# One routed tile fewer, scatter-adds that no longer queue behind empty tiles, and a rebuilt opening of the attention between two expert mixtures

## What was changed

There are 71 tiles instead of 72. There are 256 spare rows, and even and odd tiles use different halves of them; an add waits for the one before it only if the experts differ and its own tile holds rows. Between the first mixture and attention SP, ACT, DVE and PE wait only for the last product of PE, and POOL, with ACT ahead of the load of the first rows, waits for the adds. That load is issued by ACT after two weight chunks; DVE works on moments and normalisation between the chunks. The eight steps of turning and projection before the first batch get PSUM banks of their own for the first six of them. Projections go by half (q and k of heads 0 to 7, then of heads 8 to 15), and each half is stored and loaded back by itself. PE does twelve products of zeros once the first rows have come.

```diff
-NS = N * TOPK // P + E
+NS = N * TOPK // P + E - 1
-ROWS = N + P
+ROWS = N + 2 * P
...
     def wait_added(self, eng):
 
         for p in range(2):
-            eng.wait_ge(self.added[p], 16 * (NS // 2))
+            eng.wait_ge(self.added[p], 16 * ((NS + 1 - p) // 2))
...
-        do(dve.scalar_tensor_tensor(out=m.same[:, 0:NS - 1], in0=m.wsel[:, 0:NS - 1], scalar=float(E - 1),
-                                    in1=m.wsel[:, 1:NS], op0=ALU.min, op1=ALU.is_equal))
-        dve.wait_ge(self.landed_counted, 1)
+        do(dve.tensor_tensor(m.same[:, 0:NS - 1], m.wsel[:, 0:NS - 1], m.wsel[:, 1:NS], ALU.is_equal))
+        do(dve.scalar_tensor_tensor(out=m.same[:, 0:NS - 1], in0=m.wsel[:, 1:NS], scalar=float(E),
+                                    in1=m.same[:, 0:NS - 1], op0=ALU.is_equal, op1=ALU.max))
+        dve.wait_ge(self.landed_counted, 2)
...
 def before_batches():
-    return [("load", 1), ("weights", 0), ("moments", 1), ("norm", 1), *[("turn_x", 1, k) for k in range(KC)],
-            *[("qk", 1, w, t) for w in range(2) for t in range(2)], *[("v", 1, i, 0) for i in range(TB - 1)]]
+    return [("weights", 0, 4), ("moments", 1), ("weights", 4, 6), ("norm", 1), ("weights", 6, W_CHUNKS),
+            *[("turn_x", 1, k) for k in range(KC)], *[("qk", 1, w, t) for t in range(2) for w in range(2)],
+            *[("v", 1, i, 0) for i in range(TB - 1)]]
...
+    ALONE = KC + 4
+
+    def home(self, b, n):
+
+        return self.c.bank[n if isinstance(b, int) and b < 0 and n < self.ALONE else 7]
...
     def act_weights(self, act):
         for n in range(W_CHUNKS):
+            if n == 2:
+                self.mixture.wait_added(act)
+                self.load_x(act, -1)
...
-        def load_rows(b):
-            for t in range(2):
-                sp.wait_ge(self.staged_out[t], 96 * (b + 2))
-            for g in range(NG):
+        def load_rows(b, t):
+            for w in range(2):
+                sp.wait_ge(self.staged_out[w][t], 48 * (b + 2))
+                sp.sem_inc(self.c.waited, 1)
+            for g in range(t * NG // 2, (t + 1) * NG // 2):
...
-                    store_rows(w, t)
-                    if w == 1 and t == 1:
-                        load_rows(b)
+                    store_rows(b, w, t)
+                    if w == 1:
+                        load_rows(b, t)
...
-        pe.wait_ge(self.w_lo, W_CHUNKS)
         pe.wait_ge(self.const, self.CONSTS)
+        pe.wait_ge(self.x_in, 16)
+        for _ in range(12):
+            nc.tensor.matmul(c.bank[6], c.zeros[:], c.zeros[:].unsqueeze(1).to_broadcast([P, TB, P]), start=True, stop=True)
...
-            after_first(sp)
+            first.wait_tiles(sp)
             attention.sync_weights(sp)
```

More of the change, by code:

```diff
@@ L43 @@
 ROUND = 6
-assert (NS - 6) % ROUND == 0 and ROUND % XG == 0
+assert (NS - 5) % ROUND == 0 and ROUND % XG == 0
 STAGED = 3
@@ L108, in __init__ @@
         self.token = sb("token", [P, NT], F32)
-        self.spare_row = sb("spare_row", [P, 1], F32)
         self.zero_row = sb("zero_row", [P, XW], F32)
@@ L123, in __init__ @@
         self.waited = sem("waited")
-    CONSTS = 13
+    CONSTS = 12
     def sync(self, sp):
@@ L148, in pool @@
         c.did(pool.iota(self.token[:], pattern=[[P, NT]], base=-MIDDLE, channel_multiplier=1,
-                        allow_small_or_imprecise_dtypes=True))
-        c.did(pool.iota(self.spare_row[:], pattern=[[1, 1]], base=N - MIDDLE, channel_multiplier=1,
                         allow_small_or_imprecise_dtypes=True))
@@ L189, in __init__ @@
         self.ids = sb("ids", [P, NS], I32)
-        self.landed = sb("landed", [P, NS], I32)
+        self.landed = sb("landed", [P, NS + 1], I32)
         self.expert_of = sb("expert_of", [P, NS, E], F32)
@@ L227, in __init__ @@
             self.same = sb("same", [P, NS], F32)
+            self.spare = sb("spare", [P, NS + 1], F32)
             self.wsel = sb("wsel", [P, NS], F32)
@@ L309, in sync @@
         sp.wait_ge(c.const, c.CONSTS)
-        sp.dma_start(self.xf_d[SPARE:ROWS, :], c.zero_row[:]).then_inc(self.comb_stored, 16)
+        sp.dma_start(self.xf_d[SPARE:ROWS, :].rearrange("(b p) c -> p b c", p=P),
+                     c.zero_row[:].unsqueeze(1).to_broadcast([P, 2, XW])).then_inc(self.comb_stored, 16)
         for sum_d in self.sums:
-            sp.dma_start(sum_d[SPARE:ROWS, :], c.zero_row[:, 0:C]).then_inc(self.sum_started, 16)
+            sp.dma_start(sum_d[SPARE:ROWS, :].rearrange("(b p) c -> p b c", p=P),
+                         c.zero_row[:, 0:C].unsqueeze(1).to_broadcast([P, 2, C])).then_inc(self.sum_started, 16)
         rows = self.xf_d[0:N, :].rearrange("(t p) c -> p t c", p=P)
@@ L388, in low_parts @@
                     .then_inc(self.lo_done, 1)
-        pool.iota(m.landed[:], pattern=[[16, NS // 2], [0, 2]], base=16, channel_multiplier=0)\
+        pool.iota(m.landed[:], pattern=[[16, (NS + 1) // 2], [0, 2]], base=16, channel_multiplier=0)\
             .then_inc(self.landed_counted, 1)
+        pool.iota(m.spare[:], pattern=[[0, (NS + 1) // 2], [P, 2]], base=N - MIDDLE, channel_multiplier=1,
+                  allow_small_or_imprecise_dtypes=True).then_inc(self.landed_counted, 1)
         done = 0
@@ L423, in add @@
             elif len(self.sums) == 1:
-                landed = pool.value_load(m.landed[0:1, j - 1:j], min_val=16, max_val=16 * (NS // 2))
+                landed = pool.value_load(m.landed[0:1, j - 1:j], min_val=16, max_val=16 * ((NS + 1) // 2))
                 pool.wait_ge(self.added[1 - j % 2], landed)
@@ L438, in pool, with wait_tiles @@
                 add(j - LAG)
+    def wait_tiles(self, eng):
+        eng.wait_ge(self.y_done, NS)
     def wait_added(self, eng):
         for p in range(2):
-            eng.wait_ge(self.added[p], 16 * (NS // 2))
+            eng.wait_ge(self.added[p], 16 * ((NS + 1 - p) // 2))
     def vector(self, dve):
@@ L574, in route @@
         dve.wait_ge(self.ids_done, 1)
-        do(dve.tensor_scalar(m.wsel[:], bank[3][:, 0:NS], 0.0, c.spare_row[:, 0:1], ALU.is_equal, ALU.mult))
+        do(dve.scalar_tensor_tensor(out=m.wsel[:], in0=bank[3][:, 0:NS], scalar=0.0, in1=m.spare[:, 0:NS],
+                                    op0=ALU.is_equal, op1=ALU.mult))
         dve.scalar_tensor_tensor(out=m.ids[:], in0=bank[3][:, 0:NS], scalar=float(MIDDLE), in1=m.wsel[:],
@@ L637, in rounds @@
             body(0, j, (j >= 0, j >= 1, True, j >= 2))
-        with eng.Fori(0, (NS - 6) // ROUND) as n:
+        with eng.Fori(0, (NS - 5) // ROUND) as n:
             for r in range(4, 4 + ROUND):
                 body(n, r, (True, True, True, True))
-        for j in range(NS - 2, NS + 2):
+        for j in range(NS - 1, NS + 2):
             body(0, j, (j < NS, j <= NS, j + 1 < NS, True))
@@ L782, in steps_of_batch @@
         places[3] = [("turn_x", 1, 0), ("turn_x", 1, 1), ("qk", 1, 0, 0)]
-        places[4][0], places[4][2] = ("qk", 1, 0, 1), ("qk", 1, 1, 0)
+        places[4][0], places[4][2] = ("qk", 1, 1, 0), ("qk", 1, 0, 1)
         places[5][:2] = [("qk", 1, 1, 1), ("v", 1, 0, 0)]
@@ L886, in __init__, with staging @@
         self.hide_keys = sb("hide_keys", [P, P], BF16)
+    def staging(self, b, w, t):
+        if isinstance(b, int) and b < 0 and t:
+            return [ct[:, w, :] for ct in self.ct]
+        return [x[:, 0:T] for x in self.staged[w]]
     def rows_of(self, h):
@@ L901, in __init__ @@
     def __init__(self, core, mem, mixture):
-        self.c, self.m, self.nc = core, mem, core.nc
+        self.c, self.m, self.nc, self.mixture = core, mem, core.nc, mixture
         self.x_d = mixture.sums
@@ L926, in __init__ @@
         self.high_ready = sem("high_ready")
-        self.staged_out = two("staged_out")
+        self.staged_out = [two(f"{w}_staged_out") for w in "qk"]
         self.rows_in = [sem(f"rows_in{g}") for g in range(NG)]
@@ L975, in wait_bank @@
         eng.wait_ge(self.bank_full, self.before(self.used, b) + (n + 1))
+    ALONE = KC + 4
+    def home(self, b, n):
+        return self.c.bank[n if isinstance(b, int) and b < 0 and n < self.ALONE else 7]
     def wait_bank_free(self, eng, b, n):
         number = self.before(self.used, b) + n
+        if isinstance(b, int) and b < 0 and n < self.ALONE:
+            number = KC if n >= KC else 0
         if not isinstance(number, int) or number:
@@ L1007, in pool, with load_x @@
         self.batches(pool, walk)
+    def load_x(self, eng, b):
+        rows = self.x_d[0][bass.ds(TB * P * b + TB * P, TB * P), :].rearrange("(t p) c -> p t c", p=P)
+        eng.dma_start(self.c.x[:, bass.ds(TB * b + TB, TB), :], rows).then_inc(self.x_in, 16)
     def sync_weights(self, sp):
@@ L1031, in sync, with store_rows @@
         m = self.m
-        def store_rows(w, t):
+        def store_rows(b, w, t):
             which = (0, 1, 0) if w == 0 else (0, 0, 1)
@@ L1035, in store_rows @@
                 there = self.rows_d[w][r * DK:(r + 1) * DK, t * SLOTS:(t + 1) * SLOTS, :]
```

(66 more changed lines are left out.)

## The computation

```python
def ffn(x):                                # x: 8 x 512 x 256 float32, so N = 4096 rows, C = 256
    rn = layernorm(x) * ln_gamma + ln_beta
    probs = softmax(rn @ gate_w.T)         # 8 experts
    rw, sel = top_k(probs, 2)              # two experts for each row
    comb = sum(one_hot(sel) * rw)
    h = gelu(einsum('nc,efc->enf', x, w1)) # F = 512
    y = einsum('enf,ecf->enc', h, w2)
    return einsum('enc,ne->nc', y, comb)

x = x + 0.5 * ffn(layernorm(x))
x = x + attention(layernorm(x))            # 8 batches, 16 heads, causal, d_k = 16, d_v = 64, T = 512
x = x + 0.5 * ffn(layernorm(x))
```

## The kernel as it stood

| what | us |
|---|---|
| median of 3 runs (lowest, highest) | 1526.62 (1519.29, 1528.98) |
| the profiled execution's own time | 1523.02 |
| its span in the profile | 1521.2 |
| PE busy in the span | 1267.5 (83%) |
| DVE busy | 919.8 (60%) |
| start of the last product of the first mixture on PE | 375.46 |
| first load of attention weights issued | 389.04 |
| first scores of attention | 446.84 |

### Its profile

How to read it: one execution, slowest core, us unless ns; L and a number is a source line. 1 busy time by engine, 2 the same in 40 slices (tenths; PEclk the granted TensorE clock), 3 DMA queues, 4 the chain that set the end, 5 groups by cost and what they waited for, 6 DMA issues and landing times.

```text
span 1521.2 us, 30315 instructions
## 1 busy us (share of the span) xinstructions
PE 1267.5 (83%) x8722; PEld 1044.3 (69%) x8723; DVE 919.8 (60%) x2313; ACT 727.7 (48%) x1870; POOL 756.7 (50%) x617
## 2 busy tenths in 40 slices
PE   2729999998158999989999999999865549999996
PEld 2718888887036677767677767777545438888885
DVE  6474444444317787777777787877737654444442
ACT  3433333333126666676666666666613343333332
POOL 7615677765104434434434344344418416777774
PEclk9999999999569999999999999999985559999998
DMA  8543444443361705234261607051016434444443
GB/s 283 167 129 58 71 76 75 74 73 58 90 154 37 165 7 136 44 101 78 73 106 41 138 9 154 17 134 33 1 37 193 128 118 66 75 77 74 74 74 46
DMA packets 95236, 134.71 MB, mean 89 GB/s; under 512 B 17360, under 2 KB 60880, under 8 KB 95184
## 3 DMA queue, kind: packets, MB, share of 16 engines
q1 hardware_dynamic: 62928, 78.94, 21.6%
q0 software_dynamic: 27648, 38.36, 15.6%
q10 hardware_dynamic: 4608, 16.78, 3.5%
HBM read 72.43 MB, written 61.61 MB: 88 GB/s over the span
## 4 chain that ended last, share of the span: by engine, by line
PE 63%; DVE 16%; ACT 7%; DMA 6%; issue 5%; POOL 2%; POOLq 0%; SPq 0%; ACTq 0%; DVEq 0%; PEldq 0%
PE psum L73 14%; PE psum L75 12%; PE psum L74 12%; PE psum L1289 6%; ACT p_rows L1096 5%; DVE negmax L1185 5%; PE psum L670 4%; PE psum L1301 4%; PE psum L1230 3%; PE psum L597 3%; PE psum L664 2%; PE psum L590 2%; PE psum L1238 2%; DVE p_rows L1120 1%; DMA x_after_first<-y,ids 1%
## 5 line engine op out<-in xcount | busy, mean ns | idle before, releaser
L1120 POOL TENSOR_SCALAR p_rows<-p_rows,factor 128x128 f32<-128x128 f32 (+3 forms) x256 | 274.0, 1088 | 421.3 <-DVE factor L1194 421.3
L1096 ACT ACTIVATE p_rows<-psum,negmax 128x512 f32<-128x512 f32 (+3 forms) x512 | 263.7, 534 | 132.3 <-DVE negmax L1185 132.3
L1185 DVE TENSOR_REDUCE negmax<-psum 128x1 f32<-128x512 f32 (+3 forms) x512 | 209.4, 482 | 52.6 <-PE psum L1238 52.6
L694 ACT ACTIVATE h<-psum 128x512 f32<-128x512 f32 x144 | 86.1, 598 | 322.6 <-PE psum L75 322.6
L720 DVE TENSOR_TENSOR xt_lo<-psum,xt_hi 128x256 fp32r<-128x256 f32 x144 | 61.2, 425 | 257.8 <-ACT xt_hi L698 254.6
L413 POOL DMA_INDIRECT xg<-moe_xf,ids x144 | 142.6, 990 | 125.2 <-issue 75.7
L1289 PE MATMUL psum<-ident,p_rows 128*128 128x128 f32 x1280 | 164.9, 277 | 26.0 <-ACT p_rows L1096 22.9
L1289 PEld LDWEIGHTS psum<-ident,p_rows 128*128 128x128 f32 x1280 | 146.1, 142 | 43.1 <-ACT p_rows L1096 22.6
L73 PE MATMUL psum<-w_hi,ht_lo 128*128 x576 | 173.3, 301 | 0.2
L74 PE MATMUL psum<-w_lo,ht_hi 128*128 x576 | 161.0, 279 | 0.0
L75 PE MATMUL psum<-w_hi,ht_hi 128*128 x576 | 160.4, 278 | 0.0
(11 more groups left out here) (165 smaller groups left out, 2818.6 us busy)
## 6 DMA issues: line engine op xcount, KB each, us to landing
staged<-in_w ACTq DMA_DIRECT2D x32, 512.0 KB, 3.7
q_rows<-q_rows_d SPq DMA_DIRECT2D x64, 192.0 KB, 8.1
k_rows<-k_rows_d SPq DMA_DIRECT2D x64, 192.0 KB, 8.6
moe_xf<-xf SPq DMA_DIRECT2D x16, 512.0 KB, 4.2
q_rows_d<-xn_or_qk SPq DMA_DIRECT2D x24, 256.0 KB
k_rows_d<-xn_or_qk SPq DMA_DIRECT2D x24, 256.0 KB
x_rows<-in_x SPq DMA_DIRECT2D x4, 1024.0 KB, 14.2
x_after_first<-x_rows SPq DMA_DIRECT2D x4, 1024.0 KB, 8.8
```

The source lines that it names most:

```text
L694: act.activation(m.h[p][:], hb[p][:], ACT.Gelu).then_inc(self.gelu_done, 1)
L1096: last = act.activation(m.rows_of(h)[:, IN_ROWS[i]:IN_ROWS[i] + (i + 1) * P], s[:, AT_QUERY[i]:AT_QUERY[i] + (i + 1) * P], ACT.Exp, bias=m ...
L1120: last = eng.tensor_scalar(m.rows_of(h)[:, cut], m.rows_of(h)[:, cut], m.factor[h % 2][:, i:i + 1], None, ALU.mult)
L1185: dve.tensor_reduce(m.negmax[:, i, h % GH:h % GH + 1], s[:, AT_QUERY[i]:AT_QUERY[i] + (i + 1) * P], AX.X, ALU.max, negate=True).then_inc(s ...
```

## A guess before measuring

It took waits to set the end: TensorE inside tiles, chained scatter-adds behind them, then a serial opening of attention. Gains of 37 and 10 sum to 47 us, so 1526.6 - 47 = 1480 us, range 1467 to 1492.

## On the chip

Run time went down by 2.6%.

The changed kernel takes 1485.79 us (median of 4 runs, 1485.18 to 1486.52), the kernel before 1525.67 us beside it (1519.29 to 1528.98): ratio 0.9744, 95% interval 0.9711 to 0.9776, 39.9 us between the medians. The two profiled executions took 1523.02 and 1486.08 us, with spans of 1521.2 and 1484.2 us, so the traces have 37.0 us to account for.

A forecast was written before the change was run, and what follows sets the result against it.

The forecast's parts named there:

- TensorE does: Inside the tiles TensorE sets the end, busy 138.93 of 140 us; one tile costs about 3.6 us.
- The second mixture's end: One tile goes, 3.6 us, and the run of adds from 1497 to 1515 collapses: a gain of 10 us.
- The last add of the first mixture at 377, weights at 372: End of first mixture: weights start near 372 us; the last add, no longer waiting for its neighbour, lands near 377.
- First scores near 409: Opening of attention: turning from 388, then projections, stores and a quarter of the heads' loads; first scores near 409, not 446.8.
- A gain of 37: First scores come 37 us earlier; batches after that stay as they are, bound by their engines.
- The way to the other side: SyncE's wait for first-half stores delays heads 8 to 15 by 7 us in 8 batches: 56 us lost, 1536 us.

## Looking back

### Why the prediction was right, and which term was too large

The main cause is the one forecast: two serial stretches outside the busy loops were shortened. The changes to tiles and adds alone, with the old opening, took the kernel from 1522.67 to 1502.84 us (19.8); the rebuilt opening takes it to 1485.79, 17.0 more by the medians (19 by the ratios to the kernel before). Within the first part the rule by which empty tiles wait for one another is the largest single piece that was tried: put back alone into the changed kernel, it costs 10.5 us by the medians (1496.31) and 13 by the ratios. The products of zeros add nothing that can be measured: without them 1485.32 us.

- **"TensorE does" inside the tiles, 3.6 us a tile: held.** In 140 us of the second mixture's tile loop TensorE is busy 138.93 us before and 138.74 after; only the number of tiles changed.
- **The second mixture's end, 10 us: held, 9.7.** The lead grows from 27.3 us at its first gather to 37.0 at the end. Its largest part is the tail: the last scatter-add is issued 2.0 us behind the start of TensorE's last product instead of 8.6 (6.6 us); most of the rest is the tile that went, 2.9 us of lead at that product.
- **The last add of the first mixture at 377, weights at 372: held.** 377.9 and 371.7.
- **First scores near 409: 5 us too early, and the term that was too small is the way of q and k through DRAM.** They came at 414.06. The forecast had turning at 388 us, 9 us for turning and the first half's projections, and 11 us for two issues, a store and the loads (which add up to 408). Turning began at 389.27, since the load of the first rows took 5.9 us beside the weights where 5 had been allowed, and turning and projections took 9.3 us, up to 398.56. The last step took 15.5 us instead of 11 (398.56 to 414.06): 2.2 for two issues, 6.4 for the store, 6.9 for the loads. The kernel before had 1.2, 6.0 and 6.9 for the same steps. There too the first scores waited for only four loads, a quarter of the heads, so loading by half could not shorten the loads themselves; it only takes the other half's projections and stores out of their way.
- **"A gain of 37" carried to the end of attention: the mis-sized term.** It measured 32.8 us at the first scores and 27.9 at the end of attention. Besides the step above, the assumption that failed is that all of the lead at the first scores is kept, with the batches behind it as they were. About 1 us goes to a table load of ScalarE, 1.28 us, that now stands behind the first maxima; with one semaphore wait moved it stands ahead of them again. Some 1.3 us go to VectorE's wait for the second batch's rows, whose load SyncE issues behind both halves' stores and loads; with that load issued earlier the wait is gone. With both mended the lead is 32.3 us instead of 30.3 at the third batch's moments. Another 2.1 us go late in attention to stretches at the lower clock: 1.1 in the seventh batch (0.83 and 0.74 from 955 to 963 us; 1.00 from 985 to 993 in the kernel before) and 1.0 in the last (0.88 and 0.70 from 1040 to 1048; 1.00 from 1066 to 1080 before). Such stretches stand at other places in other runs, and what causes them was not tried. In the run with both waits mended such stretches ate these 2 us by the last batch's moments (938.23 us against 938.19), so that the 1482.55 us of that kernel can't be put down to the mending.
- **The way to the other side, SyncE's waits costing every batch: did not happen.** The lead is 30.3 us at the third batch's moments and 30.0 at the last's.
- **Why the time still lay near 1480.** The gain was forecast at 47 us and measured at 39.9, with an interval of about 34 to 44. Against the traces, which have 37.0, it was too large by 10: 4.2 at the first scores, 5.5 between them and the second mixture, 0.3 in it. That the medians differ by 39.9 is partly luck, since the profiled execution of before was 2.7 us faster than its median.

Of the opening's gain the part that one run isolates is the halves: with both halves stored before either is loaded back the kernel takes 1491.23 us, and first scores come 6.6 us later after the first load of rows. From the last add's landing to the first scores it is 57.9 us before and 36.1 after, so 21.8; the other 15 or so (21.8 - 6.6) are put down to the weights and moments that now overlap and the banks that let projections follow one another; this is read from the chain, and no run shows it or parts them.

### What to carry to other kernels

Where tiles are padded to a fixed number, see that the empty ones order nothing: give their lanes rows of their own and let them skip the waits that only real rows need; here that tail is paid at each of two ends. At the seam between two stages, look for the last thing that the next stage truly needs, start the rest before it, and put through the slow round trip only what the first step needs. Then follow the chain a few units past the first step: what was queued behind the hurried part becomes the next wait. And before a difference of a few us between two runs is put down to an edit, compare the granted clock of the stretches behind it: here such stretches moved events by up to 4 us.

### What the runs showed of the hardware

- The granted clock of TensorE went up to full speed towards the end of 4.5 us of zeros, and fell back to half at the end of the first projection, in the middle of dense work (394.6 to 397.8 at 0.50); between the zeros and that projection TensorE had been busy for 1.14 of 4.4 us. The Trainium skill, "TensorE: Matmul & The Clock Gate", section "What's actually happening", says that the gate follows how busy TensorE has recently been; these rows agree. Here a warm-up with a gap behind it bought no more than half a microsecond, which the runs can't tell from nothing.
- A table load of ScalarE took 1.28 us wherever it stood. The Trainium skill, "ScalarE: Activation LUTs", section "What ACT_TABLE_LOAD costs", gives about 1283 ns for the load itself, which agrees. Ahead of ScalarE's wait for the first maxima (at 409.23, with the exponential at 417.21) it cost nothing; an added semaphore wait at the head of the batch moved it behind the awaited maxima (416.84, with the exponential at 418.13).
- Transfers took longer beside others. With the old rule put back, two adds beside the weight loads took 5.73 us and 5.30 us, and the next one, with less traffic beside it, 3.82 (DMA share 0.90 from 374 to 378 us, 0.27 from 384 to 388). The load of 512 KB of rows took 5.93 us in the changed kernel, with the weight loads beside it, and 3.74 in that run, where it came later.
- A short stretch of attention at the lower clock costs about 1 us. In the changed kernel the way from one head's factor to the next across the middle of a batch took 6.40 us at the full clock (622.76 to 629.16) and 7.25 in the seventh batch, at 0.83 and 0.74 (959.49 to 966.74). The stretches stand at different places in different runs, so events in two traces can differ by some us for this alone.
